# Two-layer graph network on eight cores: the first projection in two passes behind a gate, and a last pair of tiles that is closed tile by tile over two store queues

## The chip, the cores and the metric

One Trainium2 chip, 8 cores, one graph of the batch on each. The metric is the device time in microseconds of the slowest core. A core has TensorE (PE, with its weight loads as PEld), VectorE (DVE), ScalarE (ACT), GpSimd (POOL), SyncE (SP, which issues the DMAs of the kernel before) and 16 DMA engines.

## The reference, cut to what matters

```python
deg = jnp.sum(adj, axis=-1, keepdims=True)
agg = jnp.einsum('bij,bjf->bif', adj, x) / jnp.maximum(deg, EPS)
x   = layernorm(x + relu(jnp.concatenate([x, agg], 2) @ W.T))      # layer 0, W is 256 x 512
Ah  = adj + I;  dh = rsqrt(sum(Ah, -1));  An = dh * Ah * dh.T
x   = layernorm(x + relu(An @ x @ kernel + bias))                  # layer 1
```

Eight graphs of 1024 nodes and 256 features, all in float32.

## The kernel before

**Tiling.** A graph is 8 tiles (T) of 128 nodes; the 256 features are 2 blocks (FT) of 128. All products run in fp32r, and each is made of three: every operand is split into a rounded part (`_hi`) and a rest (`_lo`), and hi x hi, hi x lo and lo x hi are added up in PSUM. The rounding is mostly a copy on ACT (for the first w1 half and the first xT tile on DVE), the rest a subtraction on DVE.

**Stages of TensorE, in order.** (1) Products of a tile of ones (`keep_busy`), WARM = 14 of them, into bank 7. (2) The projection x W of both halves of W at once, 512 columns wide: tile t goes to PSUM bank t, 6 products for each tile (2 feature blocks f, 3 parts), 48 in all. `first_products` writes out by hand the order for tiles 0 and 1, with FILL = 10 more products of ones between the products of w's block 0 and those of block 1; then tiles 2 to 7 follow, each with its six products in a row. (3) `aggregate(t)` for t = 0 to 7: adj times y, 24 products of 256 to 258 columns per tile, into the same bank t once ACT and DVE have read the projection out of it. (4) `gather`: adj times the scaled x1, in three pieces of columns (512, 256, 256), with `project1` of layer 1 between them. (5) The last pair of tiles, 6 and 7: block 0 products, then the hi products of block 1 for both tiles, then, once the rest `gath_lo` of the last piece is there, one product for each tile, which raises `proj1_done`.

**What the other engines do.** ACT: `round_xt(g)`, `read_y(t)` (rounds y out of the bank and copies the second projection out into x1, one semaphore `xw1_out` for both), `round_adj(t)`. DVE: `lower_xt`, `lower_w`, `lower_y`, `lower_adj`, then `residual0` and `inverse_roots0` for pairs of tiles (layernorm of layer 0). POOL makes the diagonal blocks with the identity added, which SP writes back by DMA. The order on each engine is written out by hand; each engine works through its own list in order, and waits on semaphores.

**Loads.** SP issues all of them from one queue: w block 0 (256 KB), xT tile 0 (128 KB, both feature blocks), w block 1 (256 KB), xT tile 1 (128 KB), three xT pairs (256 KB each), then adj tiles (512 KB each), x, k, bias.

**The end.** DVE works `unscaled1` for tiles 6 and 7, then `residual1` for 6 and 7, then statistics of tile 7; ACT meanwhile takes the moments of tile 6 by two passes with a sum. One square root serves both tiles (`root1(3)`: it waits for tile 6's variance of ACT and for tile 7's moments of DVE). Then tile 7 is scaled on DVE and tile 6 on ACT, and SP stores first tile 7 (`out_last[1]`), then tile 6 (`out_last[0]`).

Of the kernel before, what the change touches and what calls it, by code (L numbers as in the profile page):

```python
# [10 lines left out]
P = 128  # L11
B, N, F = 8, 1024, 256
T = N // P
# [5 lines left out]
XT_GROUPS = ((0, 1), (1, 2), (2, 4), (4, 6), (6, 8))  # L19
WARM = 14  # L20
# [8 lines left out]
def gnn_two_layers(nc, adjT, x, xT_first, xT_pairs, w, k, bias, out, out_last):  # L29
# [7 lines left out]
    with ctx:  # L37
# [14 lines left out]
        xt_raw = sb("xt_raw", [P, T, FT, P], F32, LINE)  # L52
        xt_hi = sb("xt_hi", [P, T, FT, P], F32R, LINE)
        xt_lo = sb("xt_lo", [P, T, FT, P], F32R, LINE)

        w_raw = sb("w_raw", [P, FT, 2 * F])
# [44 lines left out]
        w_loaded = [sem(f"w_loaded{f}") for f in range(FT)]  # L101
        xt_loaded = [sem(f"xt_loaded{g}") for g in range(len(XT_GROUPS))]
# [7 lines left out]
        xt_hi_dve, xt_hi_act, xt_lo_done = sem("xt_hi_dve"), sem("xt_hi_act"), sem("xt_lo_done")  # L110
        y_done, y_lo_done, xw1_out = sem("y_done"), sem("y_lo_done"), sem("xw1_out")
        adj_hi_done, adj_lo_done = sem("adj_hi_done"), sem("adj_lo_done")
# [7 lines left out]
        diag_placed = [sem(f"diag_placed{t}") for t in range(T)]  # L120
# [35 lines left out]

        @block.sync
        def _(sp):
            def load_xt(g):
                t0, t1 = XT_GROUPS[g]  # L160
                source = xT_first[g] if g < 2 else xT_pairs[g - 2]
                sp.dma_start(xt_raw[:, t0:t1], source).then_inc(xt_loaded[g], 16)
# [7 lines left out]
            def load_w(f):  # L170
                sp.dma_start(w_raw[:, f], w[f]).then_inc(w_loaded[f], 16)  # L171
# [50 lines left out]
        def _(act):  # L222
# [3 lines left out]
            def round_xt(g):  # L226
                t0, t1 = XT_GROUPS[g]
                act.wait_ge(xt_loaded[g], 16)
                copy(xt_hi[:, t0:t1], xt_raw[:, t0:t1]).then_inc(xt_hi_act, 1)
# [54 lines left out]
            for f in range(FT):  # L284
                act.wait_ge(w_loaded[f], 16)
                copy(w_hi[:, f, 0:F], w_raw[:, f, 0:F]).then_inc(w2_hi_done, 1)
            for g in range(1, len(XT_GROUPS)):
                round_xt(g)
                if g >= 3:
                    read_y(g - 3)  # L290
            read_y(2)
            read_y(3)
            for t in range(TH, T - 1):
                round_adj(t - TH)
                read_y(t)
            read_y(T - 1)
            for t in range(TH - 1, T):
                round_adj(t)
# [10 lines left out]
            for f in range(FT):  # L309
# [16 lines left out]
                                 scale=rstd1[:, T - 2:T - 1]).then_inc(last_scaled_act, 1)  # L326

        @block.vector
        def _(dve):
# [3 lines left out]
            def lower_xt(g):  # L333
                t0, t1 = XT_GROUPS[g]
                minus(xt_lo[:, t0:t1], xt_raw[:, t0:t1], xt_hi[:, t0:t1]).then_inc(xt_lo_done, 1)

            def round_w1(f):
                dve.wait_ge(w_loaded[f], 16)
                nc.vector.tensor_copy(w_hi[:, f, F:2 * F], w_raw[:, f, F:2 * F]).then_inc(w1_hi_done, 1)

            def lower_w(f):
                dve.wait_ge(w2_hi_done, f + 1)
                dve.wait_ge(w1_hi_done, f + 1)
                minus(w_lo[:, f], w_raw[:, f], w_hi[:, f]).then_inc(w_lo_done, 1)

            def lower_y(t):

                dve.wait_ge(xw1_out, t + 1)
                minus(y_lo[:, t], banks[:, t, 0:F], y_hi[:, t, 0:F]).then_inc(y_lo_done, 1)

            def lower_adj(t):
                dve.wait_ge(adj_hi_done, t + 1)
                minus(a_lo[:, :, cols(t)], raw[:, t], a_hi[:, :, cols(t)]).then_inc(adj_lo_done, 1)
# [68 lines left out]


# [80 lines left out]
            dve.wait_ge(xt_loaded[0], 16)  # L504
            nc.vector.tensor_copy(xt_hi[:, 0], xt_raw[:, 0]).then_inc(xt_hi_dve, 1)  # L505
            dve.wait_ge(xt_hi_dve, 1)
            lower_xt(0)
            round_w1(1)
            lower_w(0)
            for g in range(1, len(XT_GROUPS)):  # L510
                dve.wait_ge(xt_hi_act, g)
                lower_xt(g)
                if g == 1:
                    lower_w(1)
                if g >= 3:
                    lower_y(g - 3)
            lower_y(2)
            lower_y(3)
            for t in range(TH, T - 1):
                lower_adj(t - TH)  # L520
                lower_y(t)
            lower_y(T - 1)
            lower_adj(TH - 1)
            lower_adj(TH)
            lower_adj(TH + 1)
            residual0(0)
            lower_adj(TH + 2)
            inverse_roots0(0)
            lower_adj(TH + 3)
            for q in range(1, T // 2):  # L530
                residual0(q)
                lower_x1s(2 * q - 2)
                lower_x1s(2 * q - 1)
                inverse_roots0(q)
# [56 lines left out]
        def _(pe):  # L591
# [10 lines left out]

            def keep_busy(n):
# [4 lines left out]
            def first_products():  # L608

                def part(t, f, left, right, last=False):  # L610
                    return mm(banks[:, t], left[:, t, f], right[:, f], start=f == 0 and left is xt_hi and right is w_hi,
                              stop=last)

                pe.wait_ge(w2_hi_done, 1)
                pe.wait_ge(w1_hi_done, 1)
                pe.wait_ge(xt_hi_dve, 1)
                part(0, 0, xt_hi, w_hi)
                pe.wait_ge(xt_lo_done, 1)
                part(0, 0, xt_lo, w_hi)
                keep_busy(FILL)  # L620
                pe.wait_ge(w2_hi_done, 2)
                pe.wait_ge(w1_hi_done, 2)
                part(0, 1, xt_hi, w_hi)
                part(0, 1, xt_lo, w_hi)
                pe.wait_ge(xt_hi_act, 1)
                part(1, 0, xt_hi, w_hi)
                part(1, 1, xt_hi, w_hi)
                pe.wait_ge(w_lo_done, 1)
                part(0, 0, xt_hi, w_lo)
                pe.wait_ge(xt_lo_done, 2)  # L630
                part(1, 0, xt_lo, w_hi)
                part(1, 1, xt_lo, w_hi)
                pe.wait_ge(w_lo_done, 2)
                part(0, 1, xt_hi, w_lo, True).then_inc(y_done, 1)
                part(1, 0, xt_hi, w_lo)
                part(1, 1, xt_hi, w_lo, True).then_inc(y_done, 1)
# [41 lines left out]
            first_products()  # L678
            for g, (t0, t1) in enumerate(XT_GROUPS):
                for t in range(max(t0, 2), t1):  # L680
                    pe.wait_ge(xt_lo_done, g + 1)
                    for f in range(FT):
                        mm(banks[:, t], xt_hi[:, t, f], w_hi[:, f], start=f == 0)
                        mm(banks[:, t], xt_hi[:, t, f], w_lo[:, f])
                        last = mm(banks[:, t], xt_lo[:, t, f], w_hi[:, f], stop=f == FT - 1)
                    last.then_inc(y_done, 1)
# [80 lines left out]
```

## Time and profile before

| | us |
|---|---|
| median of 2 runs | 79.22 (78.86 and 79.58) |
| the profiled execution | 78.72 |
| span of its slowest core, core 1 | 76.9 |
| spans of the eight cores | 76.1 to 76.9 |
| PE busy in core 1 | 68.6 (89%), 456 products |
| DVE, ACT, POOL busy in core 1 | 53.6, 34.0, 17.1 |

The span runs from the first to the last instruction of the profiled core; the 1.8 us between it and the execution's time lie around it. A row of a timeline gives start, duration, engine, line, operation, output and inputs, the count of merged instructions, and in brackets the idle time before and what ended it. Almost all products have line 593, which is the helper `mm`, so they are told apart by their tiles.

### The profile page before, as it was taken

Reading aid. Unit: us, or ns where it says so; the run is one execution under the profiler, and the core shown is the slowest. Engines: PE = TensorE matmul, PEld = TensorE weight load, DVE = VectorE, ACT = ScalarE, POOL = GpSimd, SP = SyncE. Lnnn points to the kernel's source line nnn. Section 1 sums busy time; section 2 is a strip of 40 time slices with the busy share of each in tenths; the row PEclk is TensorE's granted clock in tenths of the full one; section 3 lists DMA queues with packets and bytes.
Section 4 is the critical chain, followed back from the end, with each engine's and each line's share of the span. In section 5 each row is a group of like instructions: output and inputs, shape, how many; then the busy total and the mean of one; then the engine's idle time right before and its main releaser. Section 6 shows DMA issues by size and latency. Waiting matters only on the chain.

```text
span 76.9 us, 1303 instructions; the slowest of 8 cores (76.1 to 76.9 us)
## 1 busy us (share of the span) xinstructions
PE 68.6 (89%) x456; PEld 63.4 (82%) x456; DVE 53.6 (70%) x170; ACT 34.0 (44%) x72; POOL 17.1 (22%) x31
## 2 busy tenths in 40 slices
PE   3999999999999999999999999999999999994000
PEld 3969688888999999999999887889999999993000
DVE  1051877399788999998994999305289972977930
ACT  6021586998782853613618115006001445135920
POOL 3000005639899999300000000000000000000000
PEclk9999999999999999999999999999999999999755
DMA  1969989999999931211211200000000030300312
GB/s 11 266 118 287 291 284 322 303 339 337 332 330 296 313 96 39 68 37 44 68 34 34 68 0 0 0 0 0 9 0 0 4 136 0 134 2 0 136 57 84
DMA packets 5766, 9.38 MB, mean 122 GB/s; under 512 B 640, under 2 KB 3328, under 8 KB 5760
## 3 DMA queue, kind: packets, MB, share of 16 engines
q1 hardware_dynamic: 5760, 9.31, 39.1%
q8 instruction: 3, 0.05, 0.3%
q14 instruction: 3, 0.02, 0.2%
HBM read 7.21 MB, written 1.05 MB: 107 GB/s over the span
## 4 chain that ended last, share of the span: by engine, by line
PE 85%; DMA 4%; DVE 3%; ACT 3%; issue 1%; SPq 0%; ACTq 0%
PE banks L593 85%; DMA xt_raw<-xT_first 4%; DVE u L426 1%; ACT squares L274 1%; ACT squares L271 1%; ACT x L325 1%; SPq L171 0%; DVE rs_corr L490 0%; DVE x L431 0%; ACT rs_root L264 0%; DVE xt_hi L505 0%; DVE rs_recip L452 0%; DVE rstd L494 0%; ACTq L324 0%
## 5 line engine op out<-in xcount | busy, mean ns | idle before, releaser
L593 PE MATMUL banks<-y_hi,adj_hi 128*128 128x258 f32 x64 | 18.1, 283 | 0.0
L593 PE MATMUL banks<-y_hi,adj_lo 128*128 128x258 f32 x64 | 18.0, 281 | 0.0
L593 PE MATMUL banks<-y_lo,adj_hi 128*128 128x256 f32 x64 | 18.0, 281 | 0.0
L593 PE MATMUL banks<-adj_hi,x1s_hi 128*128 128x256 f32 (+1 forms) x48 | 15.3, 319 | 0.0
L593 PE MATMUL banks<-adj_hi,x1s_lo 128*128 128x256 f32 (+1 forms) x48 | 15.3, 319 | 0.0
L593 PE MATMUL banks<-adj_lo,x1s_hi 128*128 128x256 f32 (+1 forms) x48 | 15.3, 319 | 0.0
L593 PEld LDWEIGHTS banks<-y_lo,adj_hi 128*128 128x128 f32 x64 | 12.1, 189 | 0.0
L593 PEld LDWEIGHTS banks<-y_hi,adj_hi 128*128 128x128 f32 x64 | 12.1, 189 | 0.0
L593 PEld LDWEIGHTS banks<-y_hi,adj_lo 128*128 128x128 f32 x64 | 12.1, 188 | 0.0
L331 DVE TENSOR_TENSOR adj_lo<-adj_raw,adj_hi 128x1024 fp32r<-128x1024 f32 x8 | 9.9, 1234 | 1.5 <-ACT adj_hi L224 1.5
L224 ACT ACTIVATE adj_hi<-adj_raw 128x1024 fp32r<-128x1024 f32 x8 | 8.6, 1070 | 2.6 <-DMA adj_raw<-adjT 2.6
L593 PEld LDWEIGHTS banks<-adj_hi,x1s_hi 128*128 128x128 f32 x48 | 9.0, 188 | 0.7
L593 PEld LDWEIGHTS banks<-adj_hi,x1s_lo 128*128 128x128 f32 x48 | 9.0, 188 | 0.7
L593 PEld LDWEIGHTS banks<-adj_lo,x1s_hi 128*128 128x128 f32 x48 | 9.0, 188 | 0.7
L214 POOL TENSOR_TENSOR adj_diag<-adj_raw,ident 128x128 f32<-128x128 f32 x8 | 5.7, 709 | 12.4 <-DMA adj_raw<-adjT 12.3
L593 PE MATMUL banks<-w_hi,xt_hi 128*128 128x512 f32 x16 | 6.7, 426 | 0.2 <-DVE xt_hi L505 0.2
L218 POOL TENSOR_TENSOR adj_diag_lo<-adj_diag,adj_diag_hi 128x128 fp32r<-128x128 f32 x8 | 6.5, 816 | 0.6
L593 PE MATMUL banks<-warm 128*128 128x256 f32 x24 | 5.5, 410 | 1.2 <-DVE warm L501 1.2
L251 ACT ACTIVATE x<-x,neg_mean_rstd,rs_inverse 128x256 f32<-128x256 f32 x7 | 3.9, 595 | 5.7 <-DVE neg_mean_rstd L397 5.7
L593 PEld LDWEIGHTS banks<-warm 128*128 128x128 f32 x24 | 5.3, 321 | 1.3 <-DVE warm L501 1.2
L593 PE MATMUL banks<-w_hi,xt_lo 128*128 128x512 f32 x16 | 6.3, 406 | 0.0
L426 DVE SCALAR_TENSOR_TENSOR u<-banks,rs_inverse,bias_sb 128x256 f32<-128x256 f32 x8 | 3.7, 479 | 3.6 <-PE banks L593 3.6
(73 smaller groups left out, 112.9 us busy)
## 6 DMA issues: line engine op xcount, KB each, us to landing
adj_raw<-adjT SPq DMA_DIRECT2D x8, 512.0 KB, 13.0
x_sb<-x SPq DMA_DIRECT2D x2, 512.0 KB, 15.0
xt_raw<-xT_pairs SPq DMA_DIRECT2D x3, 256.0 KB, 6.7
out<-x SPq DMA_DIRECT2D x3, 256.0 KB, 2.1
w_raw<-w SPq DMA_DIRECT2D x2, 256.0 KB, 4.4
adj_hi<-adj_diag_hi SPq DMA_DIRECT2D x8, 64.0 KB, 1.8
adj_lo<-adj_diag_lo SPq DMA_DIRECT2D x8, 64.0 KB, 1.9
xt_raw<-xT_first SPq DMA_DIRECT2D x2, 128.0 KB, 4.5
```

Of the source, the lines that this page charges most:

```text
L214: nc.gpsimd.tensor_tensor(diag[:, t], raw[:, t, t], ident[:], ALU.add).then_inc(diag_sum, 1)
L218: nc.gpsimd.tensor_tensor(diag_lo[:, t], diag[:, t], diag_hi[:, t].bitcast(F32), ALU.subtract).then_inc(diag_done, 1)
L224: return nc.scalar.activation(o, i, ACT.Copy)
L251: nc.scalar.activation(x1[:, t], x1[:, t], ACT.Identity, scale=inv[:, t, 1:2], bias=nb[:, t:t + 1]).then_inc(x1_done, 1)
L271: nc.scalar.activation(squares[:], x1[:, t], ACT.Copy, scale=-1.0 / (F * root_f), accum_out=shift_part[:]).then_inc(act_mean_done, 1)
L274: nc.scalar.activation(squares[:], x1[:, t], ACT.Square, scale=1.0 / root_f, bias=shift_part[:], accum_out=moments1[:, t, 1:2]).then_inc(a ...
L325: nc.scalar.activation(x1[:, T - 2], x1[:, T - 2], ACT.Copy, scale=rstd1[:, T - 2:T - 1]).then_inc(last_scaled_act, 1)
L331: return nc.vector.tensor_tensor(o, a, hi.bitcast(F32), ALU.subtract)
L426: nc.vector.scalar_tensor_tensor(u1[:, t % 2], proj1_bank(t), inv[:, t, 0:1], bias_sb[:], ALU.mult, ALU.add).then_inc(u1_done, 1)
L593: return nc.tensor.matmul(o, stationary, moving, start=start, stop=stop)
```

## The change

The projection is done in two passes over the feature blocks. The first pass (`first_half`) makes the 24 products of block 0 for all tiles, the second (`second_half`) the 24 of block 1, and only in the second does any tile's bank become complete. The loads follow this: one leading transfer, `head`, holds w's block 0 and block 0 of xT's tiles 0 and 1 (384 KB); then block 0 of tiles 2 and 3 (128 KB), of tiles 4 to 7 (256 KB), w's block 1 (256 KB), block 1 of xT in two transfers of 256 KB. That is six transfers ahead of adj, where there were seven; the bytes are the same. All first copies of xT and w's first halves go to ACT.

TensorE waits for w's rest of block 0 and for the rests of the first two xT groups together (the gate), after 24 instead of 14 products of ones, and then makes the FILL = 10 products of ones before the first product of the projection.

On ACT `read_y` is split: `round_y(t)` only rounds y, and `read_xw1(t)` copies the other half out later, behind `y_lo_done`. adj tile 0 is rounded by DVE. The orders of ACT and DVE are written out anew up to the end of `residual0`. `aggregate(t)` waits for `adj_lo_done` and `xw1_out`.

At the end the last subtraction is cut into two halves (`lower_last_gath`), one for each tile; TensorE closes tile 6 with its three products of block 1 and then tile 7 with its three; DVE takes `unscaled1`, `residual1` for tile 6, then for tile 7; the store of tile 6 is issued by ACT.

```diff
-XT_GROUPS = ((0, 1), (1, 2), (2, 4), (4, 6), (6, 8))
-WARM = 14
+XT_GROUPS = ((0, 0, 2), (0, 2, 4), (0, 4, 8), (1, 0, 4), (1, 4, 8))
+WARM = 24
...
-            load_w(0)
-            load_xt(0)
-            load_w(1)
-            for g in range(1, len(XT_GROUPS)):
-                load_xt(g)
+            sp.dma_start(head_raw[:], head).then_inc(head_loaded, 16)
+            load_xt(1)
+            load_xt(2)
+            sp.dma_start(w1_raw[:], w1).then_inc(w1_loaded, 16)
+            load_xt(3)
+            load_xt(4)
...
-            for scaled, t in ((last_scaled_dve, T - 1), (last_scaled_act, T - 2)):
-                sp.wait_ge(scaled, 1)
-                sp.dma_start(out_last[t - (T - 2)], x1[:, t]).then_inc(out_stored, 16)
+            sp.wait_ge(last_scaled_dve, 1)
+            sp.dma_start(out_last[1], x1[:, T - 1]).then_inc(out_stored, 16)
...
-            def read_y(t):
-
+            def round_y(t):
                 act.wait_ge(y_done, t + 1)
-                copy(y_hi[:, t, 0:F], banks[:, t, 0:F])
+                copy(y_hi[:, t, 0:F], banks[:, t, 0:F]).then_inc(y_hi_done, 1)
+
+            def read_xw1(t):
+
+                act.wait_ge(y_lo_done, t + 1)
                 copy(x1[:, t], banks[:, t, F:2 * F]).then_inc(xw1_out, 1)
...
+            round_w2(0)
+            round_xt(0)
+            round_xt(1)
+            round_xt(2)
+            round_w2(1)
+            round_xt(3)
+            round_xt(4)
+            round_y(0)
+            round_y(1)
+            read_xw1(0)
...
+            act.wait_ge(last_scaled_act, 1)
+            act.dma_start(out_last[0], x1[:, T - 2]).then_inc(out_stored, 16)
...
+            def lower_last_gath(i):
+
+                half = slice(i * P, (i + 1) * P)
+                at = cols(T - 2 + i)
+                dve.wait_ge(g_hi_done, 3 * FT)
+                minus(gath_lo[:, 1, at], gath_bank(2, 1)[:, half], gath_hi[:, 1, at]).then_inc(g_lo_done, 1)
...
+            lower_xt(0)
+            lower_w(0)
+            lower_xt(1)
+            lower_xt(2)
+            round_w1(1)
+            lower_w(1)
+            lower_xt(3)
+            lower_xt(4)
+            dve.wait_ge(adj_loaded[0], 16)
+            nc.vector.tensor_copy(a_hi[:, :, cols(0)], raw[:, 0]).then_inc(adj_hi_first, 1)
+            lower_y(0)
+            lower_y(1)
+            lower_adj(0)
...
-            lower_gath(2, 1)
+            lower_last_gath(0)
+            lower_last_gath(1)
             shift1(2)
-            for step in (unscaled1, residual1):
-                for t in range(6, 8):
-                    step(t)
+            for t in range(6, 8):
+                unscaled1(t)
+                residual1(t)
...
+            def first_half():
...
+                pe.wait_ge(w_lo_done, 1)
+                pe.wait_ge(xt_lo_done, 2)
+                keep_busy(FILL)
+                for g in range(3):
+                    _, t0, t1 = XT_GROUPS[g]
+                    if g == 2:
+                        pe.wait_ge(xt_lo_done, g + 1)
+                    for t in range(t0, t1):
+                        part(t, xt_hi, w_hi, True)
+                        part(t, xt_hi, w_lo)
+                        part(t, xt_lo, w_hi)
+
+            def second_half():
+
+                pe.wait_ge(w_lo_done, 2)
+                for g in (3, 4):
+                    _, t0, t1 = XT_GROUPS[g]
+                    pe.wait_ge(xt_lo_done, g + 1)
+                    for t in range(t0, t1):
+                        mm(banks[:, t], xt_hi[:, 1, t], w_hi[:, 1])
+                        mm(banks[:, t], xt_hi[:, 1, t], w_lo[:, 1])
+                        mm(banks[:, t], xt_lo[:, 1, t], w_hi[:, 1], stop=True).then_inc(y_done, 1)
...
             def aggregate(t):
-                pe.wait_ge(adj_hi_done, t + 1)
                 pe.wait_ge(adj_lo_done, t + 1)
+                pe.wait_ge(xw1_out, t + 1)
...
-            for t in last_pair:
+            for i, t in enumerate(last_pair):
                 mm(proj1_bank(t), gath_hi[:, 1, cols(t)], k_hi[:, 1])
                 mm(proj1_bank(t), gath_hi[:, 1, cols(t)], k_lo[:, 1])
-            pe.wait_ge(g_lo_done, 3 * FT)
-            for t in last_pair:
+                pe.wait_ge(g_lo_done, 3 * FT + i)
                 mm(proj1_bank(t), gath_lo[:, 1, cols(t)], k_hi[:, 1], stop=True).then_inc(proj1_done, 1)
```

## Rows read from the trace of the kernel before

**Rows 1.** Spans of the cores and their mean granted clock, cores 1 and 3.

```profile
core 1: 76.9 us, clock 0.970
...
core 3: 76.8 us, clock 0.979
```

**Rows 2.** The chain that ended last, core 1: start, duration, what.

```profile
7.84 62.09 PE banks L593 x429
```

**Rows 3.** Timeline of core 1, the start and the first products of the aggregation.

```profile
1.19 3.35 PE L593 MATMUL banks<-warm 128*128 128x256 f32 x14 [1.19 <-DVE warm L501]
...
4.27 0.29 DVE L505 CAST xt_hi<-xt_raw 128x256 fp32r<-128x256 f32 x1
...
5.70 2.11 PE L593 MATMUL banks<-warm 128*128 128x256 f32 x10
...
7.37 0.42 ACT L224 ACTIVATE w_hi<-w_raw 128x256 fp32r<-128x256 f32 x1 [3.10 <-DMA w_raw<-w]
...
8.02 0.42 ACT L224 ACTIVATE xt_hi<-xt_raw 128x256 fp32r<-128x256 f32 x1 [0.24 <-DMA xt_raw<-xT_first]
...
8.47 0.42 DVE L331 TENSOR_TENSOR xt_lo<-xt_raw,xt_hi 128x256 fp32r<-128x256 f32 x1 [0.21 <-ACT xt_hi L224]
...
8.82 0.68 DVE L331 TENSOR_TENSOR w_lo<-w_raw,w_hi 128x512 fp32r<-128x512 f32 x1
...
9.42 0.68 DVE L331 TENSOR_TENSOR xt_lo<-xt_raw,xt_hi 128x512 fp32r<-128x512 f32 x1
...
10.46 0.39 PE L593 MATMUL banks<-w_hi,xt_hi 128*128 128x512 f32 x1
...
18.64 0.28 PE L593 MATMUL banks<-y_hi,adj_hi 128*128 128x258 f32 x1
```

**Rows 4.** Timelines of cores 0, 4 and 3, in this order, the start.

```profile
5.35 1.34 PE L593 MATMUL banks<-warm 128*128 128x256 f32 x10
...
5.67 0.42 ACT L224 ACTIVATE w_hi<-w_raw 128x256 fp32r<-128x256 f32 x1 [1.33 <-DMA w_raw<-w]
...
8.59 0.73 PE L593 MATMUL banks<-w_hi,xt_hi 128*128 128x512 f32 x2 [1.06 <-ACT xt_hi L224]
```

**Rows 5.** Windows of core 1: busy by engine, granted clock, DMA share, GB/s.

```profile
3.70:4.20 0.50, 0.50 (x4) 0.50 (x3) 0.29 (x1) 0.35 (x1) 0.00 (x0) 1.00 1.40 260
...
4.70:5.20 0.50, 0.49 (x1) 0.39 (x2) 0.32 (x1) 0.00 (x0) 0.00 (x0) 1.00 0.18 23
```

**Rows 6.** The costliest groups (page), and the timeline of core 1, DVE.

```profile
L331 DVE TENSOR_TENSOR adj_lo<-adj_raw,adj_hi 128x1024 fp32r<-128x1024 f32 x8 | 9.9, 1234 | 1.5 <-ACT adj_hi L224 1.5
...
41.72 0.16 DVE L360 TENSOR_SCALAR deg_c<-banks 128x2 f32<-128x2 f32 x1 [1.03 <-PE banks L593]
```

**Rows 7.** Timeline of core 1, the end.

```profile
69.04 0.42 DVE L331 TENSOR_TENSOR gath_lo<-banks,gath_hi 128x256 fp32r<-128x256 f32 x1
...
69.63 0.40 PE L593 MATMUL banks<-k_hi,gath_lo 128*128 128x256 f32 x2
69.95 0.88 DVE L426 SCALAR_TENSOR_TENSOR u<-banks,rs_inverse,bias_sb 128x256 f32<-128x256 f32 x2 [0.42 <-PE banks L593]
...
70.74 0.75 DVE L431 SCALAR_TENSOR_TENSOR x<-u,x 128x256 f32<-128x256 f32 x2
...
71.99 0.18 DVE L440 BATCH_NORM_AGGREGATE moments<-stats 128x2 f32<-128x6 f32 x1
...
72.37 0.30 ACT L264 ACTIVATE rs_root<-moments,eps 128x2 f32<-128x2 f32 x1
...
73.41 0.51 ACT L325 ACTIVATE x<-x,rstd 128x256 f32<-128x256 f32 x1 [0.35 <-DVE rstd L494]
...
73.86 0.84 SPq L200 DMA_DIRECT2D out_last<-x  x2
```

**Rows 8.** The tile out_last, issue to landing, on core 1 and on core 2.

```profile
DMA to landing us min/median/max: 2.2/2.3/2.3
...
DMA to landing us min/median/max: 1.7/1.7/1.8
```

More of the change, by code:

```diff
@@ L26, with gnn_two_layers @@
 LN_EPS = 1e-5
-def gnn_two_layers(nc, adjT, x, xT_first, xT_pairs, w, k, bias, out, out_last):
+def gnn_two_layers(nc, adjT, x, head, xT_pair, xT_quads, w1, k, bias, out, out_last):
     ctx = ExitStack()
@@ L51, in gnn_two_layers @@
         ident = sb("ident", [P, P])
[L52 to L56, printed above, removed]
+        xt_raw = sb("xt_raw", [P, FT, T, P], F32, LINE)
+        head_raw = sb("head_raw", [P, 2 * F + 2 * P], F32, LINE)
+        xt_hi = sb("xt_hi", [P, FT, T, P], F32R, LINE)
+        xt_lo = sb("xt_lo", [P, FT, T, P], F32R, LINE)
+        w1_raw = sb("w1_raw", [P, 2 * F])
         w_hi = sb("w_hi", [P, FT, 2 * F], F32R)
@@ L99, in gnn_two_layers @@
         banks = ctx.enter_context(nc.psum_tensor("banks", [P, 8, 512], F32))
-        w_loaded = [sem(f"w_loaded{f}") for f in range(FT)]
-        xt_loaded = [sem(f"xt_loaded{g}") for g in range(len(XT_GROUPS))]
+        head_loaded, w1_loaded = sem("head_loaded"), sem("w1_loaded")
+        xt_loaded = [head_loaded] + [sem(f"xt_loaded{g}") for g in range(1, len(XT_GROUPS))]
+        w_loaded = [head_loaded, w1_loaded]
+        diag_placed = [sem(f"diag_placed{t}") for t in range(T)]
         adj_loaded = [sem(f"adj_loaded{t}") for t in range(T)]
@@ L155, in moments1_count, with xt_group, xt_source @@
             return min(t + 1, T - 1)
+        def xt_group(tile, g):
+            f, t0, t1 = XT_GROUPS[g]
+            return tile[:, f, t0:t1]
+        def xt_source(g):
+            if g == 0:
+                return head_raw[:, 2 * F:2 * F + 2 * P].rearrange("p (t q) -> p t q", t=2)
+            return xt_group(xt_raw, g)
+        w_raw = [head_raw[:, 0:2 * F], w1_raw[:]]
         @block.sync
@@ L226, in round_xt, with round_w2 @@
             def round_xt(g):
-                t0, t1 = XT_GROUPS[g]
                 act.wait_ge(xt_loaded[g], 16)
-                copy(xt_hi[:, t0:t1], xt_raw[:, t0:t1]).then_inc(xt_hi_act, 1)
-            def read_y(t):
+                copy(xt_group(xt_hi, g), xt_source(g)).then_inc(xt_hi_done, 1)
+            def round_w2(f):
+                act.wait_ge(w_loaded[f], 16)
+                copy(w_hi[:, f, 0:F], w_raw[f][:, 0:F]).then_inc(w2_hi_done, 1)
+            def round_y(t):
                 act.wait_ge(y_done, t + 1)
-                copy(y_hi[:, t, 0:F], banks[:, t, 0:F])
+                copy(y_hi[:, t, 0:F], banks[:, t, 0:F]).then_inc(y_hi_done, 1)
+            def read_xw1(t):
+                act.wait_ge(y_lo_done, t + 1)
                 copy(x1[:, t], banks[:, t, F:2 * F]).then_inc(xw1_out, 1)
@@ L283, in _ @@
             nc.scalar.preload_act_table(ACT.Sqrt)
[L284 to L297, printed above, removed]
+            round_w2(0)
[8 more added lines that the diff above has]
+            read_xw1(0)
+            round_y(2)
+            round_adj(1)
+            round_y(3)
+            round_y(4)
+            round_y(5)
+            read_xw1(1)
+            round_y(6)
+            round_y(7)
+            round_adj(2)
+            read_xw1(2)
+            read_xw1(3)
+            round_adj(3)
+            read_xw1(4)
+            read_xw1(5)
+            read_xw1(6)
+            read_xw1(7)
+            for t in range(TH, T):
                 round_adj(t)
@@ L343, in lower_w @@
                 dve.wait_ge(w1_hi_done, f + 1)
-                minus(w_lo[:, f], w_raw[:, f], w_hi[:, f]).then_inc(w_lo_done, 1)
+                minus(w_lo[:, f], w_raw[f], w_hi[:, f]).then_inc(w_lo_done, 1)
             def lower_y(t):
-                dve.wait_ge(xw1_out, t + 1)
+                dve.wait_ge(y_hi_done, t + 1)
                 minus(y_lo[:, t], banks[:, t, 0:F], y_hi[:, t, 0:F]).then_inc(y_lo_done, 1)
             def lower_adj(t):
-                dve.wait_ge(adj_hi_done, t + 1)
+                if t:
+                    dve.wait_ge(adj_hi_done, t)
+                else:
+                    dve.wait_ge(adj_hi_first, 1)
                 minus(a_lo[:, :, cols(t)], raw[:, t], a_hi[:, :, cols(t)]).then_inc(adj_lo_done, 1)
@@ L503, in _ @@
             round_w1(0)
-            dve.wait_ge(xt_loaded[0], 16)
-            nc.vector.tensor_copy(xt_hi[:, 0], xt_raw[:, 0]).then_inc(xt_hi_dve, 1)
-            dve.wait_ge(xt_hi_dve, 1)
             lower_xt(0)
+            lower_w(0)
+            lower_xt(1)
+            lower_xt(2)
             round_w1(1)
[L509 to L520, printed above, removed]
-                lower_y(t)
[L522 to L525, printed above, removed]
+            lower_w(1)
[6 more added lines that the diff above has]
+            lower_adj(0)
+            for t in range(2, 6):
+                lower_y(t)
+            lower_adj(1)
+            lower_y(6)
+            lower_y(7)
+            for t in range(2, 5):
+                lower_adj(t)
             residual0(0)
-            lower_adj(TH + 2)
+            lower_adj(5)
             inverse_roots0(0)
[L529 to L534, printed above, removed]
+            lower_adj(6)
+            residual0(1)
+            lower_adj(7)
+            lower_x1s(0)
+            lower_x1s(1)
+            inverse_roots0(1)
+            residual0(2)
+            lower_x1s(2)
+            lower_x1s(3)
+            inverse_roots0(2)
+            residual0(3)
+            lower_x1s(4)
+            lower_x1s(5)
+            inverse_roots0(3)
             norm_last()
@@ L601, in project, with part @@
                 return last
+            def first_half():
+                def part(t, left, right, start=False):
+                    return mm(banks[:, t], left[:, 0, t], right[:, 0], start=start)
+                pe.wait_ge(w_lo_done, 1)
[18 more added lines that the diff above has]
+                        mm(banks[:, t], xt_lo[:, 1, t], w_hi[:, 1], stop=True).then_inc(y_done, 1)
             def keep_busy(n):
@@ L606, in keep_busy @@
                     mm(banks[:, 7, 0:F], warm[:, 0:P], warm[:], start=True, stop=True)
[L608 to L636, printed above, removed]
             def aggregate(t):
-                pe.wait_ge(adj_hi_done, t + 1)
                 pe.wait_ge(adj_lo_done, t + 1)
+                pe.wait_ge(xw1_out, t + 1)
                 for j in range(T):
@@ L677, in _ @@
             keep_busy(WARM)
[L678 to L686, printed above, removed]
+            first_half()
+            second_half()
             pe.wait_ge(ones_ready, 1)
@@ L748, in one_graph @@
             "x": x[b].reshape(2, TH, P, F).transpose(0, 2, 1, 3),
-            "xT_first": xT[:2],
-            "xT_pairs": xT[2:].reshape(T // 2 - 1, 2, P, FT, P).transpose(0, 2, 1, 3, 4),
+            "head": np.concatenate([w[0], xT[0, :, :2].reshape(P, 2 * P)], axis=1),
+            "xT_pair": xT[0, :, 2:4],
+            "xT_quads": np.stack([xT[f, :, t0:t1] for f, t0, t1 in XT_GROUPS[2:]]),
         }
```

28 lines of the change are left out of this document (13 added, 15 removed).

## Prediction

> **What bounds the kernel now.** I read the list of cores first: they end within a per cent of each other, core 1 last [rows 1], so every core's start counts. Then the chain of waits: from 7.84 us on TensorE runs without a gap for 62.09 us [rows 2]. What can move the time is therefore what lies ahead of that stretch, what lies behind it, and anything new that would break it. The timeline of the start shows the front: the products of ones, the copies that follow the landing of the loads, and the first product of the aggregation at 18.64 us [rows 3]. Tile 2's first product starts at 10.46, and from there 36 products fill the time to 18.64, 0.227 us each. All 48 in one row would take 10.9 us, so core 1's projection ended as if an unbroken row had begun at 18.64 - 10.9 = 7.7 us. On core 3 the broken row is plainer: it waits 1.06 us for an xT tile before its product at 8.59 [rows 4]. That is the number to beat: after the gate and the ten products of ones, the first product has to start before 7.7 us.
>
> **The start, step by step.** The ten more products of ones: the first 14 take 3.35 us from 1.19, to 4.54 [rows 3]. Ten more cost 2.11 us at the pace of core 1's fill [rows 3] or 1.34 at that of core 0's [rows 4], so they end at 5.9 to 6.7. They cost nothing while the gate opens later.
>
> The gate, lower bound. The leading transfer carries what w's block 0 and xT's tile 0 carried, and both had landed on core 1 by 4.27, when DVE copies the xT tile [rows 3]. From there: two copies of 0.42 on ACT (first w, then xT) to 5.11; DVE subtracts for xT (0.42), and starts w's rest 0.35 later (8.47 to 8.82) and the second xT group's rest another 0.60 later (8.82 to 9.42), which takes 0.42 [rows 3]: 5.13 + 0.35 + 0.60 + 0.42 = 6.50. This holds if the second transfer (128 KB) lands by 5.6, so that its copy on ACT is done when DVE wants it.
>
> The gate, upper bound. The second transfer takes the place that w's block 1 had, the next bytes behind the same 384 KB. That block's copy started at 7.37 on core 1 [rows 3], but at 5.67 on core 4 [rows 4]: the loads all but stop in between, from 260 GB/s to 23 GB/s half a microsecond later [rows 5]. If the new transfer is caught as the old one was, its copy (0.42) and subtraction (0.42), with two hand-overs of some 0.03, put the gate at 7.37 + 0.90 = 8.27 on a core like core 1; on a core like core 4 at 6.57. Half the bytes, asked for one place earlier, mostly get through before the stop; but the slowest of eight cores decides. I take the point a fifth of the way between 6.50 and 8.27, nearer to the lower row: 6.85.
>
> Behind the gate the ten products of ones stand alone on the path. The two products at 69.63 take 0.40 where one takes 0.28, so one follows another after 0.12 us [rows 7]; ten are 1.2 us. First product: 8.05. The later transfers don't break the row: tiles 4 to 7 are wanted 12 products (2.7 us) later, at 10.8, and block 1 after 24 (5.5 us), at 13.5. The end of the projection is 8.05 + 10.9 = 18.95 where it was 18.64: **the start loses 0.3 us** on core 1 (gains 0.0 at the lower bound of the gate, loses 1.7 at the upper).
>
> **The new orders of ACT and DVE.** They lie beside TensorE's row. All eight y tiles now come in the second pass, 0.68 us apart, from about 14.2 on. DVE has to do eight subtractions of 0.42 (the shape of the one at 8.47 [rows 3]) and two of adj at 1.23 [rows 6], 5.8 us, before adj tile 1 is wanted at about 18.95 + 24 x 0.12 = 21.8: 7.6 us are there. Tile 7's y rest is ready about 1 us after the projection's end, if DVE isn't behind, and is wanted as the last of eight, 21 products or 2.5 us after it. The copy of adj tile 0 that DVE takes over is at most the price of a subtraction of that size, 1.23, and DVE stood idle 1.03 us ahead of its last `residual0` [rows 6], so at most 0.2 us of it reach the gather, whose later tiles wait in a row of 24.6 us. ACT's copies out of bank t are due only when tile t's turn comes, 2.9 us apart. I cost this at nothing; without the cover it would be the 1.23 once. Moving a DMA fewer past SP costs nothing either: the loads behind run at the rate of the engines.
>
> **The end.** TensorE closed tile 6 with a product that started at 69.63, behind the four hi products of both tiles [rows 7]; behind two of them it starts 2 x 0.12 = 0.24 earlier, provided that the halved subtraction (0.42 from 69.04; a shape of 1024 takes 1.23 [rows 6], so half of 256 is about 0.28) is there at 69.35, which it is. DVE starts tile 6 at 69.71. Its next step waits for its own result, 0.48 + 0.03, so `residual1` starts at 70.22 where it started at 70.74, and ACT's two passes end 0.52 earlier. Tile 7 hardly moves: it starts 0.37 behind tile 6's residual, and its own residual ends at 71.52 where it ended at 70.74 + 0.75 = 71.49. The common root started at 72.37 behind ACT; now tile 7's moments decide, ready at 71.99 + 0.18 + 0.03 = 72.20, and the root starts at 72.22. Of the 0.52 us only **0.15 reach the scaling**.
>
> Then the stores. SP issued two in 0.84 us from 73.86, so the second at 74.28; tile 6's scaling on ACT had ended at 73.92 [rows 7]. With ACT issuing, tile 6's store starts at 73.92 - 0.15 + 0.03 = 73.80, **0.48 earlier**. Both old stores took 2.2 to 2.3 us to land [rows 8], although they overlapped, so the second didn't wait for the first, and I expect the full 0.48 to reach the end, less a little for two stores that now meet: 0.45. Bounds: 0.15 if the second store just queues behind the first, or if ACT's first use of its queue costs 0.3 more than SP's (no row shows an issue by ACT), 0.6 if issue by ACT is quicker.
>
> The Trainium skill ("DMA: Bandwidth & Descriptors", section "Issuing engines are not separate DMA queues") says that transfers from several engines run on the same 16 DMA engines, and that a second issuing engine saves only the sequencer's issue time. By that rule this edit is worth the 0.42 us of one issue and no bandwidth; the rows agree in so far as one issue takes just that.
>
> **Sum.** +0.33 - 0.45 = -0.12: 78.6 against the profiled execution's own 78.72. That execution lies 0.5 below the median of the runs, 79.22, which is within their spread; against the median, **79.1**. I forecast no change that 2% (1.6 us), about what a measurement of this kernel can tell from no change, would show.
>
> **The rivals.**
>
> *The gate opens early on every core.* The second transfer lands with the first; the lower bound holds, less 0.3 where the first transfer is quicker as one piece than as two. Start -0.3, end -0.6: -0.9, 78.3. For it: core 4 had its third transfer at 5.67. Against: it must hold on eight cores at once.
>
> *The second transfer is caught in the stop of the loads on one core.* Gate 8.27, start +1.7, end -0.45: +1.3, 80.5, slower than before. It decides where that transfer lands later than about 5.9. For it: core 1's and core 3's rows. Against: 128 KB is half of what was caught.
>
> *The clock of TensorE stays low behind the gate.* On core 1 the ten fill products took 2.11 us, on core 0 1.34, though the column of granted clock reads 1.00 (2.4 GHz) in the windows shown [rows 3 to 5]; core 1 was still at the pace of 1.2 GHz until nearly 7.8, after 6.6 us of nearly unbroken products. Now TensorE can stand idle between the last product of ones and the gate. If on one core the rise slips behind the gate by as much again as core 1's came behind core 0's, say to 10.5, then 10.5 - 6.85 = 3.6 us run at half the pace and lose 1.8. Sum -0.12 + 1.8 = +1.7: 80.9, slower. It decides once the rise comes later than the first product, 8.05. Against it: core 3 stood 1.06 us and its products came on at full pace [rows 4].
>
> The Trainium skill ("TensorE: Matmul & The Clock Gate", section "What's actually happening") says that the throttled state is the default and that activity releases it. By that rule an idle wait ahead of the gate works against the change, and the ten products behind it would work for it; no row shows such a slip.
>
> *The second store queue does nothing.* The end gains 0.15 only: +0.33 - 0.15 = +0.2, 79.4.
>
> **How the numbers follow.** The forecast 0.5, the early gate 0.2, the caught transfer 0.12, the low clock 0.08, the idle queue 0.1. Over 2% faster (under 77.6) lies only the far end of the early gate, with luck in the runs: 0.05. Over 2% slower (over 80.8) lie the low clock and the worst of the caught transfer: 0.1. The rest, 0.85, is within 2%. The range reaches from the early gate with half the spread of the runs (0.36) below it, 77.9, to the caught transfer, 80.5; the low clock and both far ends stay out.
>
> **What would show it.** First product of the projection at about 8 us on most cores and no break in it, the aggregation at about 19.0; if the gate is the fault, it shows as an idle TensorE ahead of the ten products of ones, ended by DVE's xT rest. No idle TensorE in the aggregation and the gather. At the end the root 0.15 us closer behind the last projection product, an issue of `out_last` on ACT's queue, and both stores landing together. I would be wrong if the loads stopped elsewhere than before, or if a y or adj rest came late and broke the row.

## The result, and the profile after

| kernel | median, us | runs | ratio to the kernel before, 95% interval |
|---|---|---|---|
| before | 78.84 (78.46 to 79.71) | 10 | 1 |
| changed | 79.89 (79.05 to 80.88) | 11 | 1.010 [1.006, 1.015] |

The changed kernel is 1% slower, where no visible change, on the gaining side, had been forecast. The time lies in the range; its sign and its cause do not lie in the sum. The ratios, and the spans and times beyond them further down, are taken over fast runs; the profiled execution of the changed kernel (80.33 us at a longest span of 77.7) is a slow one, so the stretches below are compared core by core.

The list of cores, which answers to [rows 1], shows spans much like those before: core 1 is 0.8 shorter, core 3 0.1 longer.

```profile
core 1: 76.1 us, clock 0.986
...
core 3: 76.9 us, clock 0.991
...
core 6: 77.7 us, clock 0.983
```

The chain of core 1 (start, duration, what) answers to [rows 2]. On this core TensorE now runs from its very first product of ones to the product that closes tile 6 without a wait: 463 products in one piece. So neither the aggregation nor the gather was broken by the new orders of ACT and DVE.

```profile
1.19 68.22 PE banks L641 x463
```

The timeline of core 1 answers to [rows 3], then the same stretch of core 6. On core 1 all 34 products of ones lie in one row that ends at 7.52; DVE's last subtraction ahead of the gate was done at 5.52 + 0.42 = 5.94. On core 6 the leading transfer landed only at 5.50, TensorE waited 1.08 us, and the ten products stand alone behind the gate, 1.43 us, the first product at 9.03.

```profile
1.19 6.33 PE L641 MATMUL banks<-warm 128*128 128x256 f32 x34 [1.19 <-DVE warm L542]
3.82 0.42 ACT L234 ACTIVATE w_hi<-head_raw 128x256 fp32r<-128x256 f32 x1 [1.80 <-DMA head_raw<-head]
...
5.52 0.42 DVE L362 TENSOR_TENSOR xt_lo<-xt_raw,xt_hi 128x256 fp32r<-128x256 f32 x1
...
7.36 0.39 PE L641 MATMUL banks<-w_hi,xt_hi 128*128 128x512 f32 x1
...
12.23 0.69 DVE L554 CAST adj_hi<-adj_raw 128x1024 fp32r<-128x1024 f32 x1 [0.62 <-DMA adj_raw<-adjT]
...
18.26 0.28 PE L641 MATMUL banks<-y_hi,adj_hi 128*128 128x258 f32 x1
```

```profile
5.50 0.42 ACT L234 ACTIVATE w_hi<-head_raw 128x256 fp32r<-128x256 f32 x1 [3.48 <-DMA head_raw<-head]
...
7.76 1.43 PE L641 MATMUL banks<-warm 128*128 128x256 f32 x10 [1.08 <-DVE xt_lo L362]
9.03 0.39 PE L641 MATMUL banks<-w_hi,xt_hi 128*128 128x512 f32 x1
...
19.93 0.28 PE L641 MATMUL banks<-y_hi,adj_hi 128*128 128x258 f32 x1
```

Over the eight cores the first product of the projection starts at 8.1 on average (7.36 to 9.03), and the aggregation at 19.01 (18.26 to 19.93), where it was 18.47 (18.0 to 19.0) before.

The end on core 1, answering to [rows 7], then the landing of `out_last` on it [rows 8]. `u` of tile 6 starts early, but each step of tile 7 now waits for DVE behind tile 6's, and the root starts at 72.00, which is 0.45 us after ACT had nothing left to do. Both stores are issued within 0.03 us on two queues. Measured from the aggregation's start, mean of the cores, `u` starts 0.14 us earlier than before, the root 0.01 later, the last store's issue 0.27 earlier, and the span ends 0.25 earlier (58.08 before, 57.83 after); the experiments below show that most of the last number is not the new end's.

```profile
69.44 0.48 DVE L467 SCALAR_TENSOR_TENSOR u<-banks,rs_inverse,bias_sb 128x256 f32<-128x256 f32 x1 [0.22 <-PE banks L641]
...
69.95 0.42 DVE L472 SCALAR_TENSOR_TENSOR x<-u,x 128x256 f32<-128x256 f32 x1
70.30 0.47 DVE L467 SCALAR_TENSOR_TENSOR u<-banks,rs_inverse,bias_sb 128x256 f32<-128x256 f32 x1
...
70.81 0.42 DVE L472 SCALAR_TENSOR_TENSOR x<-u,x 128x256 f32<-128x256 f32 x1
...
72.00 0.30 ACT L280 ACTIVATE rs_root<-moments,eps 128x2 f32<-128x2 f32 x1 [0.45 <-DVE moments L481]
...
73.56 0.33 SPq L210 DMA_DIRECT2D out_last<-x  x1
73.59 0.37 ACTq L357 DMA_DIRECT2D out_last<-x  x1
```

```profile
DMA to landing us min/median/max: 1.8/2.0/2.1
```

**Behind the span.** The start and the end explain at most half of the loss. The rest shows when each run's time is set beside the longest span of its own cores. Before, the time is 1.80 us more than that span on average and hardly varies (1.73 to 1.86, 19 to 25 runs in each of the three batches of the experiments); after, 2.51 on average (2.05 to 2.89, 9 runs). The DMA view of the changed kernel's core 5, by queue (packets, MB, share), first up to 78 us and then up to 82, shows what lies there: after the last instruction, at 77.1, one more packet of the instruction queue is moved.

```profile
q8 instruction: 3, 0.05, 0.4%
...
q8 instruction: 4, 0.07, 0.4%
```

The windows of the same core (busy by engine, granted clock, DMA share, GB/s) show it between 79 and 81 as the only traffic. The DMA view of the same core of the kernel before, from 76 to 82, is empty.

```profile
77.00:79.00 2.00, 0.00 (x0) 0.00 (x0) 0.00 (x0) 0.00 (x0) 0.00 (x0) 0.50 0.00 0
79.00:81.00 2.00, 0.00 (x0) 0.00 (x0) 0.00 (x0) 0.00 (x0) 0.00 (x0) 0.61 0.04 8
```

```profile
DMA packets 0, 0.00 MB, mean 0 GB/s; under 512 B 0, under 2 KB 0, under 8 KB 0
```

The program is 20 instructions longer than before (1323 against 1303 in the heads of the two pages): the ten products of ones and their weight loads. That this queue follows TensorE's program is seen from its third block: it is asked for at 54.8 to 55.6 us before, at 51.7 to 53.3 with ten products more at the start, and at 53.9 to 54.8 in e6 below, which has the new start without the ten. A fourth block is now fetched, 16 KB like the three others, and on four of the cores it is asked for behind their last instruction, at 78.33, 79.10, 79.31 and 78.75 us on cores 1, 3, 5 and 6. Only core 7 fetched it earlier, at 71.57; the other three show none. The fetch itself takes 0.9 to 1.3 us on these four cores, and the profiled time, 80.33, ends 1.02 us after the start of the last one, about where that block is in.

### The profile page after: what moved, and what is told of

It is laid out like the page before. It is cut to its first block, busy times and chain, and to the rows that moved or that the text cites. A ratio compares the mean times of both kernels' runs of the same rounds, so it can differ in the third digit from the quotient of the medians.

```text
span 77.1 us, 1323 instructions; the slowest of 8 cores (76.1 to 77.7 us)
## 1 busy us (share of the span) xinstructions
PE 69.3 (90%) x466; PEld 65.0 (84%) x466; DVE 54.1 (70%) x171; ACT 33.4 (43%) x72; POOL 15.5 (20%) x31
## 4 chain that ended last, share of the span: by engine, by line
PE 89%; DVE 4%; issue 1%; ACT 1%; ACTq 0%
PE banks L641 89%; DVE u L467 1%; DVE x L472 1%; ACT x L354 1%; DVE stats L477 1%; DVE rs_corr L531 0%; DVE warm L542 0%; DVE moments L481 0%; DVE rs_value L487 0%; DVE rs_recip L493 0%; DVE rstd L535 0%; DVE shift L519 0%; DVE x L522 0%; ACTq L353 0%
## 5 line engine op out<-in xcount | busy, mean ns | idle before, releaser
L641 PE MATMUL banks<-warm 128*128 128x256 f32 x34 | 7.0, 397 | 1.2 <-DVE warm L542 1.2
L641 PEld LDWEIGHTS banks<-warm 128*128 128x128 f32 x34 | 6.8, 308 | 1.2 <-DVE warm L542 1.2
L224 POOL TENSOR_TENSOR adj_diag<-adj_raw,ident 128x128 f32<-128x128 f32 x8 | 5.1, 634 | 12.5 <-DMA adj_raw<-adjT 12.5
L234 ACT ACTIVATE adj_hi<-adj_raw 128x1024 fp32r<-128x1024 f32 x7 | 7.3, 1074 | 0.2 <-DMA adj_raw<-adjT 0.2
L362 DVE TENSOR_TENSOR gath_lo<-banks,gath_hi 128x256 fp32r<-128x256 f32 (+2 forms) x7 | 3.1, 456 | 4.6 <-ACT gath_hi L234 4.4
L641 PE MATMUL banks<-w_lo,xt_hi 128*128 128x512 f32 x16 | 6.2, 390 | 0.0
L641 PE MATMUL banks<-w_hi,xt_hi 128*128 128x512 f32 x16 | 6.2, 390 | 0.0
```

The costliest lines, as they stand in the source:

```text
L224: nc.gpsimd.tensor_tensor(diag[:, t], raw[:, t, t], ident[:], ALU.add).then_inc(diag_sum, 1)
L234: return nc.scalar.activation(o, i, ACT.Copy)
L362: return nc.vector.tensor_tensor(o, a, hi.bitcast(F32), ALU.subtract)
L641: return nc.tensor.matmul(o, stationary, moving, start=start, stop=stop)
```

## The experiments

The second column of the table is the ratio to the kernel before in the same batch, with its interval; then the longest span and the time beyond it, both means. The changed kernel stands first, from the runs above.

| kernel | ratio [95%] | span | beyond |
|---|---|---|---|
| changed | 1.010 [1.006, 1.015] | 77.21 | 2.51 |
| e1_before_act_store | 1.000 [0.997, 1.004] | 76.80 | 1.80 |
| e2_after_sp_store | 1.019 [1.015, 1.023] | 77.07 | 3.09 |
| e3_before_closure | 0.999 [0.996, 1.002] | 76.85 | 1.78 |
| e4_new_start_old_end | 1.016 [1.011, 1.020] | 77.08 | 2.82 |
| e5_before_ten_at_end | 1.000 [0.997, 1.005] | 76.44 | 1.90 |
| e6_after_fill0 | 0.990 [0.986, 0.994] | 75.81 | 1.79 |
| e7_after_warm14 | 1.033 [1.027, 1.039] | 79.20 | 1.79 |
| e8_before_8_inputs | 1.000 [0.996, 1.004] | 76.63 | 1.79 |
| e9_after_twenty_at_end | 1.004 [1.000, 1.008] | 77.06 | 1.90 |
| e10_fill0_two_heads | 0.996 [0.992, 1.000] | 76.30 | 1.78 |
| e11_before_warm24_fill0 | 0.997 [0.994, 1.000] | 76.50 | 1.79 |
| e12_fill0_old_end | 0.988 [0.982, 0.995] | 75.97 | 1.79 |

**The two edits of the end, each alone in the kernel before, and taken back in the changed one.** e1 gives tile 6's store to ACT:

```
-            for scaled, t in ((last_scaled_dve, T - 1), (last_scaled_act, T - 2)):
-                sp.wait_ge(scaled, 1)
-                sp.dma_start(out_last[t - (T - 2)], x1[:, t])...
+            sp.wait_ge(last_scaled_dve, 1)
+            sp.dma_start(out_last[1], x1[:, T - 1])...
...
+            act.wait_ge(last_scaled_act, 1)
+            act.dma_start(out_last[0], x1[:, T - 2])...
```

> The kernel before with one edit: tile 6's last store is issued by ACT. Theory Q (a second store queue shortens the span and costs more around it): the largest span falls by 0.2 to 0.4 us, the time rises by 0.3 to 0.6, ratio 1.004 to 1.008. Rival S (the new start is what loses, the queue is a gain): span and time both fall by 0.3 to 0.4, ratio 0.995.

e2 is the changed kernel with that edit taken back.

> The changed kernel with both last stores on SP again. Q: the time falls by 0.4 to 0.7 against the changed kernel, to about 79.2, ratio to the kernel before about 1.003, with the largest span 0.2 to 0.4 longer than the changed kernel's. S: the time rises by 0.3 to 0.4, ratio 1.014.

e3 is the kernel before with tile 6 closed ahead of tile 7: the halved subtraction `lower_last_gath`, the third product of each tile behind its own two, and `unscaled1`, `residual1` tile by tile.

> The kernel before with one edit: tile 6 closed ahead of tile 7, stores on SP as they were. Both theories: 0.15 us less by the root that comes earlier, ratio 0.998; if the halved subtraction and the waits inside each tile eat it, 1.000.

e4 is the changed kernel with both edits of the end taken back; only the new start is left.

> The changed kernel's start and orders, the old end. S: the whole loss and more is here, ratio 1.014 to 1.018. Q: only the half microsecond by which the aggregation starts later on the mean core, ratio 1.004 to 1.008.

Measured: neither edit of the end shows in the time of the kernel before (1.000, 0.999). The stretch from the aggregation's start to the span's end, mean of the cores in each profile, is 58.08 before, 57.74 in e1, 57.96 in e3, 57.83 in the changed kernel, 57.92 in e2, 57.89 in e4: single profiles, in which the end is worth 0.1 to 0.3 us of span behind the old start and less than 0.1 behind the new, under what the runs tell. Theory Q falls with both its runs: e1 is not slower, and e2 not faster. S holds in e4 (1.016) and misses in e1, where no gain shows. The loss came with the new start: e4 has it in full. Its spans are only 0.3 longer than before; the time beyond them is 1.0 longer. That turned the question from the start to what follows the span.

**What lies beyond the span.** Four runs tell the longer program, its length and an eighth input tensor (the changed kernel has one more) apart. e5 is the kernel before with the same ten products, put behind its last product:

```
+            for _ in range(10):
+                mm(banks[:, 0, 0:F], warm[:, 0:P], warm[:], start=True, stop=True)
```

> The kernel before with ten products of ones added behind TensorE's last product, into a bank that nobody reads any more; TensorE is idle there, so they can cost nothing in the span. So far the runs of the kernel before and of the two variants with its start took 1.80 us (within 0.06) beyond the largest span, those with the new start 2.1 to 3.3. Theory F (a longer TensorE program costs around the span): the time beyond the span rises to 2.3 to 3.1, the span stays, ratio 1.007 to 1.015. Rival I (the eighth input tensor costs it): 1.80 stays, ratio 1.000.

e6 is the changed kernel without the ten products behind the gate (`FILL = 10` becomes `FILL = 0`), e7 without the ten ahead of it (`WARM = 24` becomes `WARM = 14`).

> The changed kernel without the ten products of ones behind the gate (FILL = 0), so its TensorE program has as many products as before. F: the time beyond the span is back at 1.80, and the projection starts up to 1.2 us earlier, less what its second group of tiles then waits: span 0.5 to 1.2 less than the changed kernel's, ratio to the kernel before 0.985 to 0.995. I: the span falls as much, but 2.5 beyond it stay, ratio 0.995 to 1.004.

> The changed kernel with 14 products of ones ahead of the gate, where it has 24; those behind the gate stay. F: 1.80 beyond the span, ratio to the kernel before 1.00 to 1.005 if the clock rises in time, up to 1.02 if the idle TensorE ahead of the gate keeps it low. I: 2.5 beyond the span, ratio 1.01 or more.

e8 is the kernel before with `w` handed in as two tensors, and so eight inputs.

> The kernel before with its W handed in as two input tensors, one for each block; the loads keep their order and sizes. I: the time beyond the span rises to 2.3 to 3.1, ratio 1.007 to 1.015. F: 1.80 stays, ratio 1.000.

Measured: the eighth input costs nothing (beyond 1.79, ratio 1.000). Without ten of the products, whichever ten, the time beyond falls back to 1.79, and no fourth block is fetched. e5 missed: with the ten at its end the kernel before mostly keeps 1.80 (median), though single runs reach 2.42. It has as many instructions as the changed kernel, 1323, so their number alone does not cost the 0.7. In its profile two cores fetch the fourth block, core 7 inside the span (70.15) and core 0 at 76.98, behind its span of 75.9; the time, 77.99, ends 1.01 after that. e7 missed too: beyond the span it is back at 1.79 as expected, but its ratio, 1.033, lies above the 1.02 that theory F allowed for a low clock; the start below shows why. The windows of e5's core 0:

```profile
76.00:78.00 2.00, 0.00 (x0) 0.00 (x0) 0.00 (x0) 0.00 (x0) 0.00 (x0) 0.51 0.03 8
```

The same distance stands in e2 (last fetch 79.20, time 80.21) and e4 (78.54, 79.44): in four profiles the time ends 0.9 to 1.0 us after the start of the last fetch. That core need not be the one with the longest span: the time ends 3.2 us (3.15 to 3.26) beyond the fetching core's own span in the changed kernel, e2 and e4, and 2.1 in e5. So it seems that not a longer program costs, but a block that is asked for when the span is over. If so, a still longer program should lose less, as its block is asked for earlier. e9 tests it: twenty more products behind the changed kernel's last one (the two lines of e5 with 20).

> The changed kernel with twenty products of ones added behind TensorE's last product, where TensorE is idle. Theory B (what costs is not the length of TensorE's program but that its fourth 16 KB block of instructions is fetched after the span; a still longer program asks for it earlier, while the last stores are on their way): the time beyond the span falls from 2.5 to 1.8 with the span unchanged, ratio to the kernel before 1.003 to 1.007. Rival L (every instruction more costs around the span): 2.5 to 3.5 beyond the span, ratio 1.010 to 1.020.

Measured: 1.004 [1.000, 1.008], beyond 1.90. The DMA view of its core 5 from 66 to 70 us has the block within the span; on all eight cores it comes at 67.5 to 68.3, and from 76 us on nothing is moved.

```profile
q8 instruction: 1, 0.02, 1.6%
```

With 20 more products in it the changed kernel loses most of its time beyond the span: run by run 1.84 to 1.93 against 2.05 to 2.89, while the intervals of the two ratios still overlap a little. The 0.1 us above 1.80 that remains is not explained. The count of instructions is thereby excluded as the cause, and the place of the block is left. The Trainium skill ("Runtime: NRT & Kernel Launch", section "Instruction fetch mechanics") says that instructions are refilled in blocks of 16 KiB while the engine runs on, and that crossing a block is mostly hidden; the changed kernel's trace agrees inside the span, where core 1 took in three blocks while TensorE ran its 463 products in one piece, and shows the price of one that falls behind it.

**The start.** e6 and e7 also part the ten products ahead of the gate from those behind it. The starts of e6 and of e7, on core 1 of each:

```profile
1.19 5.49 PE L641 MATMUL banks<-warm 128*128 128x256 f32 x24 [1.19 <-DVE warm L542]
...
6.40 1.02 DVE L362 TENSOR_TENSOR xt_lo<-xt_raw,xt_hi 128x256 fp32r<-128x256 f32 x2
6.96 0.47 PE L641 MATMUL banks<-w_hi,xt_hi 128*128 128x512 f32 x1 [0.28 <-DVE xt_lo L362]
...
17.97 0.28 PE L641 MATMUL banks<-y_hi,adj_hi 128*128 128x258 f32 x1
```

```profile
1.19 3.36 PE L641 MATMUL banks<-warm 128*128 128x256 f32 x14 [1.19 <-DVE warm L542]
...
6.20 2.48 PE L641 MATMUL banks<-warm 128*128 128x256 f32 x10 [1.65 <-DVE xt_lo L362]
...
8.47 0.63 PE L641 MATMUL banks<-w_hi,xt_hi 128*128 128x512 f32 x1
...
20.11 0.28 PE L641 MATMUL banks<-y_hi,adj_hi 128*128 128x258 f32 x1
```

In e6 the first product starts at 6.24 to 6.96, the aggregation at 17.70 on average (latest 17.97): 1.31 before the changed kernel and 0.77 before the old one. The wait ahead of the gate, 0.28 here and 0.59 on core 6, hardly slowed the products that follow: from the first to the aggregation it is 11.0 to 11.3 us on the eight cores, 10.9 in the changed kernel. In e7 TensorE stood idle 1.4 to 2.2 us; on six of eight cores the ten products then took 2.48 us, on cores 3 and 6 1.43. Core 3:

```profile
6.00 1.43 PE L641 MATMUL banks<-warm 128*128 128x256 f32 x10 [1.46 <-DVE xt_lo L362]
```

So the length of the wait does not part them, as core 5 waited 1.37 us and was slow. The trace's records of the granted clock do: the first one, at full clock (2.4 GHz), begins at 4.81 and 4.59 us on cores 3 and 6, and at 9.91 to 10.81 on the six others. The column of granted clock reads 1.00 ahead of the first record too, in e7 and in [rows 5], but no record stands behind that: in the kernel before, the changed one, e6 and e7 the products follow one another at 0.83 ns per column ahead of the first record and at 0.44 to 0.47 behind it (medians of each core). On the six cores the clock had thus not risen when the 14 products ended at 4.54, and it rose only behind the ten. Behind 24 products a wait of 1.69 us (e10, core 3) did no harm: the first clock record begins at 4.25, and the projection took 11.0 us. In e7 the aggregation starts at 19.86 on average, and the longest span is 2.6 longer than before. That is the mechanism of the slow clock that had been a rival; with 24 products ahead of the gate it cost at most 0.4 us on a core of e6.

The Trainium skill ("TensorE: Matmul & The Clock Gate", section "What's actually happening") says that the throttled state is the default and that activity releases it; by that rule a core whose clock has not been released when the wait begins goes on slowly behind it, and e7's trace agrees by the pace, 0.25 us for a product of ones against 0.14.

**What else e6 can take.** e10 cuts its leading transfer in two (w's block, then xT's two tiles), against a late landing like that of core 6:

```
-            sp.dma_start(head_raw[:], head).then_inc(head_loaded, 16)
+            sp.dma_start(head_raw[:, 0:2 * F], w0).then_inc(w0_loaded, 16)
+            sp.dma_start(head_raw[:, 2 * F:2 * F + 2 * P], xT_head).then_inc(head_loaded, 16)
```

> The changed kernel with FILL = 0 and the leading transfer cut in two again (w's block 0, then xT), one transfer more on SP. If one leading transfer is worth something, the gate opens later, by up to 0.5 us, ratio to the kernel before 0.992 to 0.997; if it is neutral, 0.990 as with FILL = 0 alone.

e11 moves all 24 products of ones ahead of the old one-pass projection (`WARM = 24`, `FILL = 0` in the kernel before).

> The kernel before with its 24 products of ones all in front (WARM = 24, FILL = 0), the one pass kept. If the gain of FILL = 0 comes from the two passes, this stays at 1.000 (0.996 to 1.006), since its products still wait for the third and fourth transfer; if it comes from having no products of ones behind the first real ones, 0.990 to 0.995.

e12 is e6 with the old end (e4's edit).

> The changed kernel with FILL = 0 and the old end (tiles 6 and 7 together, both stores on SP). My prediction's 0.45 us for the new end would make this 0.996, against 0.990 with the new end; if the new end is worth the 0.25 us by which the stretch from the aggregation to the end of the span was shorter, 0.993.

Measured: e10's ratio rests on three runs; its aggregation starts at 17.80 on average (latest 18.36), no better than e6, and it stays inconclusive. e11 gains about 0.3% (0.6% at most), so the placing of the products alone does little; by the middle values most of e6's gain needs the two passes with their loads and orders, though the two intervals meet at 0.994. e12 cannot be told from e6 (intervals overlap; 57.8 us from the aggregation's start to the span's end in both) and shows no sign of the 0.45 or 0.25 us that its expectation took off the end: the new end is not what makes e6 fast. **The best kernels are e6 and e12**; e6 is at 0.990 [0.986, 0.994] of the kernel before, 2% under the changed one.

## Why the prediction was wrong

**The sum, "against the profiled execution's own 78.72".** It took what lies around the span as fixed, 1.8 us, and so put the change there at nothing. This is the step that failed. The ten products were counted as 1.2 us of TensorE's time and not as 20 instructions: they push the program over a block of the instruction queue, the block is fetched after the last instruction, and the time beyond the span grows by 0.7 us (1.80 to 2.51). No part of the working asked what the program costs after its last store. Nor would the sign have come out without it: in e4 the span alone is 0.3 longer than before, by the next step.

**The start, +0.33.** The steps held: first product at 8.05 forecast, 8.1 measured on average; an unbroken row of 10.9 us; ten products of ones alone behind the gate. The size was off: the aggregation starts 0.54 later on average, the latest core 0.9. The sum had set the changed kernel's middling core against core 1 of the kernel before, and core 1 was one of its later ones (18.64, mean 18.47). Nor did the gate open as worked out: on core 1 it opened at 5.94, below the lower bound of 6.50 and before the products ahead of it had run out, so there the pace of the products set the start; on core 6 it was the leading transfer that came late, not the second.

**The orders of ACT and DVE, 0.** Right: one piece of 463 products. DVE's copy of adj tile 0 took 0.69 us, within the bound of 1.23.

**The end, -0.45.** Mis-sized: the stretch behind the aggregation's start became 0.25 us shorter, but e4 with the old end already has 57.89 of it, so 0.06 belongs to the new end there, and nothing that the runs tell. The root was to come 0.15 earlier and came at the same place; tile 7's moments decide it, as the working said, and its `unscaled1` starts 0.35 behind tile 6's residual (forecast 0.37). But `u` of tile 6, behind which all of that hangs, started 0.14 us earlier and not 0.24, and the 0.1 us lacking there is most of what the root was to gain. Tile 7's own store waits for that chain, so the second queue had only tile 6's 0.42 to give, and the two stores now land together.

**The rivals.** The early gate came on core 1, where ten products behind it ate the gain; e6 shows what it is worth without them, -0.8 on the span. The caught transfer came on core 6, one transfer earlier than described. The slow clock stayed away, and e7 shows that it was real. Its entry noted a granted clock of 1.00 beside core 1's slow ten; core 1's first clock record begins at 7.41, so nothing stood behind that 1.00. The idle second queue is nearest to what e1 and e2 show. None of them held the late block, which made most of the loss.

**What stays open.** Why the block is fetched at 71.6 on one core, after 78 on others and never on three; why, on the cores that fetch it late, it is asked for anywhere from 1.1 to 2.25 us behind their own last instruction; and why the time beyond the longest span is 2.8 to 3.1 with the old end or the old store queue and 2.5 with the new. That the end of the time hangs on the fetch rests on the four profiles and on e6, e7 and e9; the fetch itself was not moved alone.

## What to carry to other kernels

Set each run's time beside the longest span of its cores before explaining a small difference: a cost outside the span shows in no row of an engine. Look at the instruction queue, and count added instructions against where its last block falls; here ten products cost 0.7 us by their place in the program, and twenty more gave most of it back. Products that keep TensorE busy belong ahead of the gate; those behind it delayed the work here by 1.3 us.

## What the runs showed of the hardware

Where a 16 KB block of instructions was asked for behind the last instruction, the program ended 0.9 to 1.0 us after the start of that fetch; the three blocks inside core 1's span show as no wait. In e7, with 14 products of ones ahead of a wait of 1.4 to 2.2 us, six of eight cores ran ten products in 2.48 us instead of 1.43, and their first record of the full clock begins only at 9.9 to 10.8 us; the two cores whose record begins at 4.6 and 4.8 paid nothing for a wait as long. A copy of 128 x 1024 from float to the rounded form took DVE 0.69 us, where a subtraction of that shape takes 1.23 [rows 6].
